# Biases at the layers' seams and an earlier drain of the last expert group in a TensorE-bound transformer kernel

**Profiler page.** The page is one execution under the profiler, slowest core; times in us unless marked ns, Lnnn a source line. Parts: engine busy times, 40 slices in busy tenths (PEclk is TensorE's granted clock), DMA queues, the critical chain, the costliest instruction groups (busy, mean ns, idle before and its releaser), DMA issues.

```text
span 988.8 us, 11329 instructions
## 1 busy us (share of the span) xinstructions
PE 935.9 (95%) x3178; PEld 487.0 (49%) x3178; DVE 644.1 (65%) x1281; ACT 451.0 (46%) x745; POOL 104.7 (11%) x89
## 2 busy tenths in 40 slices
PE   7999999999999999998999988999999998789998
PEld 2566656665666656665444533333333333234443
DVE  3556566555755666554544576999999999336665
ACT  3533243442433243431001326888888887562222
POOL 0000000000000000000000010424233333220000
PEclk9999999999999999999999999999999999888999
DMA  9200000000000003002555120000000000013333
GB/s 351 95 1 1 1 1 4 1 1 1 3 0 0 0 1 88 1 1 62 135 146 149 48 59 1 0 1 0 1 0 1 0 0 1 0 38 77 87 89 99
DMA packets 17504, 38.19 MB, mean 39 GB/s; under 512 B 2416, under 2 KB 2672, under 8 KB 16944
## 3 DMA queue, kind: packets, MB, share of 16 engines
q1 hardware_dynamic: 17456, 37.61, 13.6%
HBM read 36.16 MB, written 1.44 MB: 38 GB/s over the span
## 4 chain that ended last, share of the span: by engine, by line
PE 73%; DVE 10%; issue 8%; ACT 6%; DMA 1%; POOL 1%; SPq 1%; DVEq 0%; POOLq 0%; ACTq 0%
PE bank L385 11%; PE bank L393 6%; PE bank L504 5%; PE bank L511 5%; PE bank L377 5%; PE bank L761 3%; PE bank L749 3%; PE bank L425 3%; PE bank L408 3%; PE bank L407 3%; PE bank L395 3%; PE bank L366 3%; PE bank L754 3%; PE bank L405 3%; PE bank L628 2%
## 5 line engine op out<-in xcount | busy, mean ns | idle before, releaser
L867 ACT ACTIVATE feat<-bank 128x512 f32<-128x512 f32 x128 | 75.8, 597 | 178.5 <-PE bank L385 178.3
L385 PE MATMUL bank<-stack,wfeat 128*128 128x512 f32 x256 | 127.5, 603 | 0.7 <-DVE stack L1331 0.7
L1337 DVE TENSOR_TENSOR scores<-bank,consts 128x384 f32<-128x384 f32 x128 | 71.1, 555 | 55.8 <-PE bank L395 53.3
L393 PE MATMUL bank<-feat 128*128 128x256 f32 x256 | 83.8, 409 | 4.7 <-DVE scores L1337 4.7
L1428 DVE SCALAR_TENSOR_TENSOR hh<-bank,gb 128x512 f32<-128x512 f32 x64 | 44.2, 690 | 52.8 <-PE bank L504 51.9
L858 ACT ACTIVATE stack<-bank 64x512 f32<-64x512 f32 x64 | 37.8, 591 | 88.7 <-PE bank L377 88.7
L628 PE MATMUL bank<-wk,wrwkv 128*128 128x512 f32 x128 | 66.4, 643 | 11.4 <-DVE wk L1602 9.7
L393 PEld LDWEIGHTS bank<-feat 128*128 128x128 f32 x256 | 40.4, 189 | 57.4 <-issue 36.8
L504 PE MATMUL bank<-nrm,wmoe 128*128 128x512 f32 (+1 forms) x128 | 65.4, 596 | 0.0
L511 PE MATMUL bank<-hh,wmoe 128*128 128x512 f32 x128 | 64.4, 593 | 0.0
L1343 DVE TENSOR_SCALAR den<-bank 128x4 f32<-128x4 f32 x64 | 10.4, 162 | 81.8 <-PE bank L408 81.8
(11 more groups left out here) (180 smaller groups left out, 1768.3 us busy)
## 6 DMA issues: line engine op xcount, KB each, us to landing
gb<-gates SPq DMA_DIRECT2D x96, 256.0 KB, 4.2
wrwkv<-in_wrwkv_dram SPq DMA_DIRECT2D x1, 3328.0 KB, 19.2
wgu<-in_wgu_dram SPq DMA_DIRECT2D x1, 1088.0 KB, 20.9
x<-in_x_dram SPq DMA_DIRECT2D x4, 256.0 KB, 4.4
wmoe<-in_keys_dram SPq DMA_DIRECT2D x1, 1024.0 KB, 9.8
wmoe<-in_vals_dram SPq DMA_DIRECT2D x1, 1024.0 KB, 11.7
out_dram<-x SPq DMA_DIRECT2D x4, 256.0 KB, 6.3
wdn<-in_wdn_dram SPq DMA_DIRECT2D x1, 576.0 KB, 21.8
```

The source lines that it names most:

```text
L385: pe.matmul(bank[FEAT[f % 2]][:, :], wfeat[:, h, :], stack[:, s, h, :], start=True, stop=True).then_inc(S["feat_done"], 1)
L393: pe.matmul(bank[SC][:, 0:T], fk[:, b * T:b * T + P], fq[:, b * T:(b + 1) * T], start=True, stop=True)
L867: act.activation(feat[:, p % 2, (f // 2) % 2, f % 2, :], bank[FEAT[f % 2]][:, :], ACT.Exp).then_inc(S["feat_exp"], 1)
L1337: dve.tensor_tensor(scores[:, i, :], bank[SC][:, 0:3 * P], causal, ALU.mult).then_inc(S["masked"], 1)
```

**Timings so far.**

| what | value |
| --- | --- |
| median of 3 runs | 992.89 us (991.95 to 994.45) |
| the profiled execution: its own time, its span | 990.64 us, 988.8 us |
| TensorE (PE) busy | 935.9 us, 95% |
| VectorE (DVE) busy | 644.1 us, 65% |
| ScalarE (ACT) busy | 451.0 us, 46% |
| chain that ended last, by engine | PE 73%, DVE 10%, issue 8%, ACT 6% |
| 544 to 552 us: PE, DVE, ACT busy of 8.00 us | 8.00, 4.32, 2.89 |
| 573 to 598 us: PE, DVE, ACT busy of 25.00 us | 24.49, 18.25, 4.05 |
| 598 to 616 us: PE, DVE, ACT busy of 18.00 us | 16.47, 9.96, 13.58 |
| 670 to 690 us: PE, DVE, ACT busy of 20.00 us | 18.80, 18.72, 17.09 |

**Reference program.**

```python
def _L1_attn_ref(x, ...):                     # L, B, T, C, F = (4, 8, 256, 128, 512)
    x = layernorm(x, ln0_w, ln0_b)
    for l in range(L):
        h = layernorm(x, ln1_w[l], ln1_b[l])
        hh = time_shift(h)
        xk = h * tmk[l] + hh * (1 - tmk[l])
        xv = h * tmv[l] + hh * (1 - tmv[l])
        xr = h * tmr[l] + hh * (1 - tmr[l])
        k = jnp.einsum('btc,oc->bto', xk, Wk[l])
        v = jnp.einsum('btc,oc->bto', xv, Wv[l])
        sr = jax.nn.sigmoid(jnp.einsum('btc,oc->bto', xr, Wr[l]))
        rwkv = sr * wkv(time_decay[l], time_first[l], k, v)
        x = x + jnp.einsum('bto,co->btc', rwkv, Wo[l])
        h = layernorm(x, ln2_w[l], ln2_b[l])
        hh = time_shift(h)
        xk = h * cmk[l] + hh * (1 - cmk[l])
        xr = h * cmr[l] + hh * (1 - cmr[l])
        kf = jnp.einsum('btc,fc->btf', xk, Wck[l])
        kf = jnp.square(jax.nn.relu(kf))
        kv = jnp.einsum('btf,cf->btc', kf, Wcv[l])
        x = x + jax.nn.sigmoid(jnp.einsum('btc,oc->bto', xr, Wcr[l])) * kv
    return x

def _L0_ffn_ref(x, expert_sel, keys, values):
    ...
    scores = jax.nn.relu(jnp.einsum('nd,edf->nef', xt, keys))
    scores = scores * gate_full[:, :, None]
    out = jnp.einsum('nef,efv->nv', scores, values)
```

**Patch.** The biases of layers 1 to 3 are no longer made ahead of item 0's products but in steps 3, 7 and 11, behind the r product of item s - 1, and copied there; `center2` and the first users wait for them. The r product of item 1 goes to bank 4 in place of bank 5, and is issued before the experts' sum is taken away; the first feed-forward gate and the first `ffn_down` wait accordingly. `last_down(c - 2)` is now issued ahead of `last_up(c)` for chunks 3 to 6, the first `output` comes after `last_down(7)` in place of `last_down(4)`, and the orders on VectorE and ScalarE follow.

```diff
+        BIAS_AT = 2
@@ kvr
-                b, src = ((KCR, xk), (OV, xv), (RCV if n else CEN2, xr))[i]
+                b, src = ((KCR, xk), (OV, xv), ((CEN2, KCR, RCV)[min(n, 2)], xr))[i]
                 if n == 1 and i == 2:
-                    pe.wait_ge(S["x2_added"], NG + 1)
+                    pe.wait_ge(S["y_done"], 2)
@@ center2
+                if n % NG == BIAS_AT and n // NG + 1 < L:
+                    pe.wait_ge(S["bias_taken"], 2 * (n // NG + 2))
@@ ffn_gate
+                if n == 0:
+                    pe.wait_ge(S["r_bounded"], 2)
@@ ffn_down, j == 0
+                    if n == 0:
+                        pe.wait_ge(S["x2_added"], NG + 1)
@@ chunk
+            def chunk(c):
+                last_down(c - 2)
+                last_up(c)
@@ order on TensorE
-            biases(1)
             kvr(0, 0)
-            biases(2)
-            biases(3)
+            last_up(2)
             kvr(0, 1)
+            kvr(0, 2)
 
             center1(1)
-            last_up(2)
-            last_down(1)
-            kvr(0, 2)
+            chunk(3)
+            chunk(4)
             variance1(1)
-            for c in range(3, 6):
-                last_up(c)
-                last_down(c - 1)
-            output(0)
-            last_up(6)
+            chunk(5)
+            chunk(6)
             last_down(5)
             kvr(1, 0)
-            for c in range(7, 9):
-                last_up(c)
-                last_down(c - 1)
-            center2(0)
+            last_up(7)
+            chunk(8)
+            last_down(7)
+            output(0)
             last_up(9)
             last_down(8)
+            kvr(1, 2)
+            last_up(10)
+            last_down(9)
+            center2(0)
+            last_up(11)
+            last_down(10)
+            kvr(1, 1)
             variance2(0)
-            kvr(1, 1)
             for s in range(2, STEPS):
                 do(center1, s)
                 if s == 2:
-                    last_up(10)
-                    last_down(9)
-                    last_up(11)
-                    last_down(10)
+                    last_up(12)
+                    last_down(11)
                     variance1(2)
-                    for c in range(12, C0):
+                    for c in range(13, C0):
                         last_up(c)
                         last_down(c - 1)
                     last_down(C0 - 1)
-                do(kvr, s - 1, 2)
+                else:
+                    do(kvr, s - 1, 2)
+                if (s - 1) % NG == BIAS_AT and (s - 1) // NG + 1 < L:
+                    pe.wait_ge(S["normed2"], s - 1)
+                    biases((s - 1) // NG + 1)
@@ order on ScalarE
             exp_group(norm_twice(NG - 1), SIDE0)
-            ln0_affine(NG - 1)
                 do(exp_r, s - 1)
+                if s == 1:
+                    ln0_affine(NG - 1)
@@ order on VectorE
-            norm_group(norm_twice(NG - 1), SIDE0, twice)
+            take_biases(0)
             running_max(0)
...
             own_over_past(0)
-            take_biases(0, L)
             last_hidden(2)
+            norm_group(norm_twice(NG - 1), SIDE0, twice)
             weigh_value(0)
+            last_hidden(3)
             scan_bb(0)
-            last_hidden(3)
             own_value(0)
+            last_hidden(4)
             scan_aa(0)
-            last_hidden(4)
+            norm1(1)
+            last_hidden(5)
+            shift1(1)
+            mix1(1, 0)
             receive_den(0)
-            norm1(1)
-            shift1(1)
-            last_hidden(5)
+            last_hidden(6)
+            mix1(1, 1)
+            mix1(1, 2)
+            last_hidden(7)
             receive(0)
-            mix1(1, 0)
-            mix1(1, 1)
-            last_hidden(6)
+            running_max(1)
+            last_hidden(8)
+            key_minus_past(1)
             add_output(0)
-            last_hidden(7)
-            running_max(1)
-            key_minus_past(1)
-            last_hidden(8)
-            mix1(1, 2)
             last_hidden(9)
+            key_below_max(1)
+            step_of_max(1)
+            last_hidden(10)
@@ steps on VectorE
                 do(mix2, s - 2, 1)
+                if (s - 1) % NG == BIAS_AT and (s - 1) // NG + 1 < L:
+                    take_biases((s - 1) // NG + 1)
```

More of the change, by code:

```diff
@@ L942, in floor_r @@
                     act.wait_ge(S["den2_done"], n)
-                else:
-                    act.wait_ge(S["bias_taken"], 2)
-                act.activation(er, bank[5 if n else 1][:, :], ACT.Relu, bias=bias[:, n // NG, BR:BR + 1]).then_inc(S["r_bounded"], 1)
+                if n % NG == 0:
+                    act.wait_ge(S["bias_taken"], 2 * (n // NG + 1))
+                act.activation(er, bank[(1, 4, 5)[min(n, 2)]][:, :], ACT.Relu, bias=bias[:, n // NG, BR:BR + 1]).then_inc(S["r_bounded"], 1)
             def exp_r(n):
@@ L1467, in _, with take_biases @@
             dve.wait_ge(S["decay_neg"], 1)
-            def take_biases(l, to):
+            def take_biases(l):
+                to = l + 1
                 raw = bank[1][:, 0:7 * L].rearrange("p (l i) -> p l i", l=L)
-                dve.wait_ge(S["bias_done"], to)
+                dve.wait_ge(S["bias_done"], l + 1)
                 dve.tensor_copy(bias[:, l:to, 0:BR], raw[:, l:to, 0:BR]).then_inc(S["bias_taken"], 1)
@@ L1539, in weigh_value @@
                 dve.wait_ge(S["kvr_done"], 3 * n + 2)
-                if n == 0:
-                    dve.wait_ge(S["bias_taken"], 2)
+                if n % NG == 0:
+                    dve.wait_ge(S["bias_taken"], 2 * (n // NG + 1))
                 dve.scalar_tensor_tensor(out=cur(kvb), in0=seqs(bank[3][:, :]), scalar=bias[:, n // NG, BV:BV + 1],
@@ L1633, in _ @@
             own_over_past(0)
-            take_biases(0, L)
             last_hidden(2)
+            norm_group(norm_twice(NG - 1), SIDE0, twice)
             weigh_value(0)
+            last_hidden(3)
             scan_bb(0)
-            last_hidden(3)
             own_value(0)
+            last_hidden(4)
             scan_aa(0)
-            last_hidden(4)
+            norm1(1)
+            last_hidden(5)
+            shift1(1)
+            mix1(1, 0)
             receive_den(0)
-            norm1(1)
-            shift1(1)
-            last_hidden(5)
+            last_hidden(6)
+            mix1(1, 1)
+            mix1(1, 2)
+            last_hidden(7)
             receive(0)
-            mix1(1, 0)
-            mix1(1, 1)
-            last_hidden(6)
+            running_max(1)
+            last_hidden(8)
+            key_minus_past(1)
             add_output(0)
-            last_hidden(7)
-            running_max(1)
-            key_minus_past(1)
-            last_hidden(8)
-            mix1(1, 2)
             last_hidden(9)
+            key_below_max(1)
+            step_of_max(1)
+            last_hidden(10)
             for s in range(2, STEPS):
                 finish(norm_group_moe1, s - 6)
-                do(key_below_max, s - 1)
-                do(step_of_max, s - 1)
+                if s > 2:
+                    do(key_below_max, s - 1)
+                    do(step_of_max, s - 1)
                 do(own_over_past, s - 1)
                 if s == 2:
-                    last_hidden(10)
                     last_hidden(11)
```

**Predicted.** TensorE was taken to bound the kernel where the change acts. Savings of 9.7 us less 3.7 us for the seams gave -6.0 us, so 986.9 us, range 983.0 to 991.0.

**Outcome.**

| | median, us | range, us | runs |
| --- | --- | --- | --- |
| before | 992.66 | 990.65 to 994.45 | 9 |
| changed | 985.21 | 981.18 to 989.85 | 9 |

The account below looks back on a forecast made before the run.

Parts of the forecast that it names:

- Step one: Stretch ahead of the first output: removing layers 1 to 3's biases saves about 4.5 us of TensorE plus about 1.8 us slow clock.
- Step two: Ahead of the first output: issuing that output later should fill TensorE's idle wait of 2.76 us.
- new waits near the second item's key product: Following VectorE's order by its durations, about 1 us of new waits was expected there.
- Step three: Second item's r product: placing it in bank 4 should fill the 1.30 us wait for the experts' sum to leave bank 5.
- the step behind the experts: Should give back some of the new waits, since ScalarE has item 1's r work behind it before the feed-forward; no separate size.
- The rival: Seams-alone test: VectorE's chain holds the drain; wait ahead of first output over 6 us, kernel 994 us or more; no chance given.
- Step four: Three seams, seven bias columns each: 1.0 to 1.4 us per seam, 3 to 4 us in all, VectorE's small copies included.
- I expect no clock fall there: At the three seams the granted clock should hold, because fourteen matmul records are a short run.

**Why the prediction was right, and where it missed.**

The kernel came out at 985.2 us where 986.9 us were forecast. The main cause of the gain: up to item 1's output TensorE was bound by its own work, by two waits and by a slow clock, and the change took 9.5 us out (63.27 to 53.79 us from item 0's first centering). The biases of the later layers, made there before, were the largest part, 6.3 us with the slow clock behind them. Making them at the three seams of the layers (steps 3, 7 and 11) gave 4.0 us back, so 5.5 us are left in the trace. The first stretch repeats well: up to the first feed-forward product it took 46.01, 46.01 and 46.02 us in three kernels with the same work there.

- Step one, the biases of layers 1 to 3 cost 4.5 us of TensorE there plus 1.8 us of slow clock behind them. Right. Putting them back alone lengthened the stretch to the first feed-forward product from 46.01 to 54.03 us. Of these 8.02 us, 3.5 were slow clock in that execution, so the second term is no fixed price: 1.8 us in one execution, 3.5 in another.
- Step two, the later first output fills a wait of 2.76 us. Right as to the wait, and about 1 us of it was forecast to come back as new waits near the second item's key product: there it was 0.82 us (0.56 us at the product just ahead, 0.26 us at its own), and 0.48 us stood 17 us later, ahead of a variance. With the output put back early alone the wait stood there again and the stretch was 1.67 us longer, which is what this part is worth.
- Step three, the r product in another bank saves a wait of 1.30 us and takes work from ScalarE's path. Right: with it back in the experts' bank, item 1's output came 2.17 us later, 1.54 us of it ahead of the feed-forward. It was also forecast that the step behind the experts gives some back: 8.86 us were won up to the feed-forward and 9.48 us up to item 1's output, 0.62 us more.
- The sum of these steps up to item 1's output was forecast as 9.7 us and was 9.48 us. The parts one by one, 6.3 + 1.67 + 2.17 = 10.1 us (with the slow clock of the kernel before, 1.8 us, in the first), nearly add up. The rival that the drain, the expert chunks between the first two items, is held by a chain on VectorE fell when only the biases were moved: the wait ahead of the output stayed at 2.76 us, and the stretch shrank by 4.83 us.
- Step four, each seam costs 1.0 to 1.4 us, 3 to 4 us in all. The total, 4.00 us, was right by luck, by two errors that cancel. A seam costs 0.89 us when the clock holds (17.60 us for 16.71), below the stated range: the first feed-forward product comes 1.02 us later for 1.48 us of columns, as reckoned, and a new wait on ScalarE adds 0.22 us, but the gaps around the next output, which were not reckoned, give 0.34 us back. The first cost 2.26 us.
- The statement that failed is "I expect no clock fall there". At the first seam the variance took 2.03 us for 1.10 with the granted clock at 0.50; all that was slow there cost about 1.4 us (the same seam took 20.80 us, and 19.44 us in a kernel where the clock held). With the biases at the seams and nothing else changed, two seams had a fall and all three cost 6.94 us. The kernel was then no faster than before (993.49 against 992.07 us, ratio 0.9996 [0.9972, 1.0019]), although its first steps were 4.85 us shorter.

What sets such a fall is left open. Five of the kernels run made columns at the seams. At the first, behind 2.1 us of idle time in step 3, the clock fell in three profiles of four; at later seams, behind 0.34 us, in two of eleven. But step 3 without any column had a fall in one profile of four, and in one of the three it came ahead of the columns. One profile of each kernel is too little to name the trigger, and these counts are no rates: the profile with the longest fall is of the slowest run of its kernel (the r product back in the experts' bank), and the one in which the clock held is of the fastest of its own (the output early). Making the columns one step later gave 982.8 us and a trace 1.78 us shorter, with no fall from the first to the sixteenth centering; that it avoids the falls for good is not shown.

The Trainium skill (TensorE: Matmul & The Clock Gate, Part 1) says that the gate passes one of two clocks by how busy the array has been recently, and that its phase against the kernel is free. The trace agrees on the two clocks: windows without a change of level show 1.00 or 0.50. A free phase would fit that the same instructions drew no fall, a short one or a long one in different kernels, but no run here shows it to be the reason. How busy TensorE's rows are does not tell a fall: with the biases made early they were busy 2.00 of 2.00 us in each window from 554 us on, and the clock fell at 558 us.

**What to carry to other kernels.**

One-column products, each on fresh weights, are not cheap: fourteen records took 1.48 us (681.46 to 682.94 us), as much as 1.7 full 512-column products of 0.86 us. Where a kernel is bound by TensorE, look first for such columns and for waits of one product on a bank whose other use ends late; either can be moved without changing the work. Where the work has to be done anyway, put it where the engine idles, and count it by the period of the step with and without it (0.89 us here for 1.48 us of work). And measure a change of half a per cent as distances between like instructions: the code outside the change moved by 2.5 us on either side of it between two profiles, nearly half of what the change itself was worth.

**What the runs showed of the hardware that was not expected.**

- The clock of TensorE can fall while its rows show it 100% busy: between 558 and 562 us with the biases made early, PE was busy 2.00 of 2.00 us in both windows, nearly all of it on one-column products, and the granted clock was 0.50. The fall cost 3.5 us there and 1.8 us in the kernel before.
- A record of a one-column product takes 1.48 / 14 = 0.106 us on a full clock and 2.85 / 14 = 0.204 us on the low one (614.85 to 617.70 us with the second item's r product back in the experts' bank). The weight loads seem to set this pace: from 558 to 560 us with the biases made early they were busy 2.00 of 2.00 us. The Trainium skill (TensorE: Matmul & The Clock Gate, LDWEIGHTS) gives a weight load as the columns of the weights over 1.2 in ns, an estimate of 107 ns for 128; the trace's 0.106 us on the full clock agrees with it, and on the low clock the measured 0.204 us is nearly twice that.
- Executions of one kernel spread more than the change is worth: the kernel before gave 986.21 to 996.63 us over 24 runs, with its median at 992.07. In all eight profiles the longest time at the lower clock lies behind the sixteenth centering, about 14 to 24 us of it, which this change does not touch.
